# Attention block kernel: ones multiplied on TensorE from the start, early loads laid out by partition, square-root table loaded while x comes

## The edit

VectorE, not GpSimd, writes the tile of ones, as its first instruction; TensorE multiplies ones by ones nine times before the transposes, and does four more filler matmuls (`keep_busy`) after them, whose operands VectorE now writes while x is under way. ScalarE loads the square-root table before it waits for the statistics. The host lays out x, `w_q`, `w_k` and `w_v` by partition, so that each is one DMA with one run of bytes per partition (`w_k` and `w_v` took three each). The loads of context parts 1 and 2 wait for `w_k` and for part 0. The remainder `c1l` of chunk 0 moves from GpSimd to VectorE; ScalarE takes the high parts of chunk 1 before the keys of chunk 0 leave their bank; the preparation of the up projections is divided over two chunks.

```diff
--- before.py
+++ after.py
@@ -298,7 +298,7 @@
         fold_done, fold_out = sem("fold_done"), sem("fold_out")
         ln_ready, sd_ready, xn_ready, xt_done, xt_ready = (
             sem("ln_ready"), sem("sd_ready"), sem("xn_ready"), sem("xt_done"), sem("xt_ready"))
-        dchain = sem("dchain")
+        dchain, ones_ready = sem("dchain"), sem("ones_ready")
         qp_done, qh_ready, ql_ready = sem("qp_done"), sem("qh_ready"), sem("ql_ready")
         xc_done = sem("xc_done")
         whi, wlo = sem("whi"), sem("wlo")
@@ -454,8 +454,8 @@
 
         @block.sync
         def _(sp):
-            sp.dma_start(xs[:, :, :], x.rearrange("(t p) c -> p t c", p=P)).then_inc(x_in, 16)
-            sp.dma_start(wq[:, :, :], w_q.rearrange("(a p) n -> p a n", p=P)).then_inc(qw_in, 16)
+            sp.dma_start(xs[:, :, :], x).then_inc(x_in, 16)
+            sp.dma_start(wq[:, :, :], w_q).then_inc(qw_in, 16)
 
             def context_in(i):
                 a, b = RAW[i]
@@ -465,15 +465,12 @@
                                  ctxT[part * P:part * P + rows, a * CHUNK:b * CHUNK].rearrange(
                                      "p (c k) -> p c k", k=CHUNK)).then_inc(raw_in[i], 16)
 
-            def key_value_weights(i, w, arrived):
-                sp.dma_start(wraw[:, 2 * i, :], w[0:P, :]).then_inc(arrived, 16)
-                for half in range(2):
-                    sp.dma_start(wraw[64 * half:64 * half + REST, 2 * i + 1, :], w[P:D_CTX, :]).then_inc(arrived, 16)
-
-            key_value_weights(0, w_k, kw_in)
+            sp.dma_start(wraw[:, 0:2, :], w_k).then_inc(kw_in, 16)
             context_in(0)
-            key_value_weights(1, w_v, vw_in)
+            sp.dma_start(wraw[:, 2:4, :], w_v).then_inc(vw_in, 16)
+            sp.wait_ge(kw_in, 16)
             context_in(1)
+            sp.wait_ge(raw_in[0], 32)
             context_in(2)
             sp.dma_start(wimg[:, :, :], w_img.rearrange("(a p) n -> p a n", p=P)).then_inc(cw_in, 16)
             sp.dma_start(wprm[:, :, :], w_prompt.rearrange("(a p) n -> p a n", p=P)).then_inc(cw_in, 16)
@@ -520,29 +517,29 @@
         def _(pool):
             pool.memset(ident[:], 0.0).then_inc(const_ready, 1)
             pool.memset(mask[:], 0.0).then_inc(const_ready, 1)
-            pool.memset(ones[:], 1.0).then_inc(const_ready, 1)
             pool.memset(epst[:], EPS).then_inc(const_ready, 1)
             for e in range(E):
                 pool.memset(iota8[:, e:e + 1], float(e)).then_inc(const_ready, 1)
-            pool.wait_ge(const_ready, 4 + E)
+            pool.wait_ge(const_ready, 3 + E)
             pool.affine_select(out=ident[:, :], in_=ident[:, :], compare_op=ALU.not_equal, fill=1.0, base=0,
                                pattern=[[-1, P]], channel_multiplier=1).then_inc(const_ready, 1)
 
             pool.affine_select(out=mask[:, P:2 * P], in_=mask[:, P:2 * P], compare_op=ALU.is_ge, fill=NEG, base=0,
                                pattern=[[-1, P]], channel_multiplier=1).then_inc(const_ready, 1)
 
-            for c in range(NCH - 1):
+            for c in range(1, NCH - 1):
                 cols = slice(c * CHUNK, (c + 1) * CHUNK)
                 pool.wait_ge(chi, 2 * c + 1)
+                if c == 1:
+                    pool.wait_ge(c1lo, 1)
                 if c >= 2:
                     pool.wait_ge(crlo, c - 1)
                 pool.tensor_tensor(c1l[:, cols], raw[:, c, 0, :], c1h[:, cols].bitcast(F32),
                                    ALU.subtract).then_inc(c1lo, 1)
-                if c:
-                    pool.wait_ge(chi, 2 * c + 2)
-                    pool.wait_ge(c1lo, c + 1)
-                    pool.tensor_tensor(cr[REST:P, cols], raw[0:REST, c, 1, :], cr[0:REST, cols].bitcast(F32),
-                                       ALU.subtract).then_inc(crlo, 1)
+                pool.wait_ge(chi, 2 * c + 2)
+                pool.wait_ge(c1lo, c + 1)
+                pool.tensor_tensor(cr[REST:P, cols], raw[0:REST, c, 1, :], cr[0:REST, cols].bitcast(F32),
+                                   ALU.subtract).then_inc(crlo, 1)
 
             for n in SUMMED:
                 p, j = divmod(n, NU)
@@ -579,7 +576,7 @@
                 pool.tensor_tensor(part, whole, gate_up_pieces(0, gu_h, gt_h)[k][1].bitcast(F32),
                                    ALU.subtract).then_inc(gul, 1)
 
-        CONST = 6 + E
+        CONST = 5 + E
 
 
         @block.scalar
@@ -598,13 +595,14 @@
                 act.activation(xnT[:, ct, :], XT[ct][:, 0:T], ACT.Copy).then_inc(xt_ready, 1)
 
             act.wait_ge(const_ready, CONST)
+            load_table(ACT.Sqrt)
             ln_root(0)
             xt_copy(0, 0, xnT0)
             xt_copy(0, 1, xnT0)
 
             def weights_hi(i):
 
-                act.wait_ge((kw_in, vw_in)[i], 48)
+                act.wait_ge((kw_in, vw_in)[i], 16)
                 for k, w in enumerate(((wk1h, wkrh), (wv1h, wvrh))[i]):
                     act.activation(w[:, :], wraw[:, 2 * i + k, :], ACT.Copy).then_inc(whi, 1)
 
@@ -628,6 +626,8 @@
             weights_hi(0)
             context_hi(0)
             weights_hi(1)
+            queries_hi(0)
+            context_hi(1)
 
             def values_out(half, g):
                 a, b = VG[g]
@@ -657,9 +657,8 @@
 
             for c in range(NCH):
                 if c == 0:
-                    queries_hi(0)
                     keys_hi(0, c)
-                if c + 1 < NCH:
+                elif c + 1 < NCH:
                     context_hi(c + 1)
                 if c == 2:
                     queries_hi(1)
@@ -836,11 +835,16 @@
                     dve.tensor_scalar(xn[:, tt, :], src[:, tt, :], ag[:, tt, 0:1], rs[:, tt:tt + 1],
                                       ALU.subtract, ALU.mult).then_inc(xn_ready, 1)
 
+            dve.memset(ones[:], 1.0).then_inc(ones_ready, 1)
             for bd in (bdq, bdk, bdv):
                 dve.memset(bd[:], 0.0).then_inc(bd_zero, 1)
             link(dve.memset(gsel[:, :], 0.0))
             for r in range(4):
                 dve.memset(gsel[32 * r:32 * r + 1, :], 1.0).then_inc(gsel_ready, 1)
+            dve.wait_ge(const_ready, CONST)
+            dve.tensor_copy(eyer[:, :], ident[:, :]).then_inc(gsel_ready, 1)
+            dve.wait_ge(ones_ready, 1)
+            dve.tensor_scalar(negr[:, :], ones[:, :], -1.0 / XD, None, ALU.mult).then_inc(gsel_ready, 1)
             dve.wait_ge(x_in, 16)
             layernorm(0, xs, xn0)
             def weights_lo(i):
@@ -857,6 +861,9 @@
             def context_lo(c):
                 w = keys_of(c)
                 cols = slice(c * CHUNK, c * CHUNK + w)
+                if c == 0:
+                    dve.wait_ge(chi, 1)
+                    dve.tensor_tensor(c1l[:, cols], raw[:, c, 0, :], c1h[:, cols].bitcast(F32), ALU.subtract).then_inc(c1lo, 1)
                 dve.wait_ge(chi, 2 * c + 2)
                 rest = raw[0:REST, c, 1, :] if c < NCH - 1 else DEN[0:REST, 0:w]
                 dve.tensor_tensor(cr[REST:P, cols], rest, cr[0:REST, cols].bitcast(F32), ALU.subtract).then_inc(crlo_v, 1)
@@ -884,29 +891,26 @@
                 dve.wait_ge(pr_max, 4 * NCH * (p + 1))
                 dve.tensor_reduce(m4[:, p % 2, :], mx[:, :, :], AX_X, ALU.max).then_inc(top_ready, 1)
 
-            def up_projections():
-
-                dve.wait_ge(const_ready, CONST)
+            def up_projections(bds):
+
                 dve.wait_ge(up_in, 16 * 10)
-                for bd in (bdq, bdk):
+                for bd in bds:
                     for k in range(2):
                         dst = bd[:, :, 16:24].rearrange("p h (m two) -> p h m two", two=2)
                         src = bd[:, :, 8:16].rearrange("p h (m two) -> p h m two", two=2)
                         dve.tensor_copy(dst[:, :, :, k], src[:, :, :, 1 - k]).then_inc(bd_ready, 1)
-                dve.tensor_reduce(e24[:, :], ident[:, :].rearrange("p (r k) -> p k r", r=4)[:, 24, :], AX_X, ALU.max).then_inc(e24_ready, 1)
-                dve.tensor_copy(eyer[:, :], ident[:, :]).then_inc(gsel_ready, 1)
-                dve.tensor_scalar(negr[:, :], ones[:, :], -1.0 / XD, None, ALU.mult).then_inc(gsel_ready, 1)
-
+
+            dve.tensor_reduce(e24[:, :], ident[:, :].rearrange("p (r k) -> p k r", r=4)[:, 24, :], AX_X, ALU.max).then_inc(e24_ready, 1)
             for c in range(NCH):
                 if c + 1 == NCH - 1:
                     context_lo(c + 1)
-                if c == 6:
-                    up_projections()
                 keys_lo(0, c)
                 for k in range(4):
                     look_max(0, c, k)
                 if c in (1, 3):
                     queries_lo(c // 2)
+                if c in (5, 6):
+                    up_projections(((bdq,), (bdk,))[c - 5])
             pair_max(0)
             dve.wait_ge(misc_in, 32)
             dve.wait_ge(xn_ready, TT)
@@ -1170,8 +1174,13 @@
                         if i == TT - 1:
                             ins.then_inc(xt_done, 1)
 
+            pe.wait_ge(ones_ready, 1)
```

(15 more changed lines are left out.)

## What the kernel has to compute

```python
def layer(x, ctx_768, ...):
    x = x + xattn(layernorm(x), ctx_768)   # 8 heads of 64; keys: context, 64 prompt tokens, the 256 tokens of x
    x = x + attn(layernorm(x))             # 16 heads, latent projections, rotary, causal
    x = x + ffn(layernorm(x))              # base SwiGLU and 8 experts, top 2 by a router
    return x
# xattn: q = xn @ w_q; ctx = [context, prompt @ w_prompt, xn @ w_img]; k = ctx @ w_k; v = ctx @ w_v
#        softmax(q k^T / 8) v, then @ w_out + b_out
```

## Where the time went without the edit

| what | value |
|---|---|
| time, median of 3 runs | 435.96 us (435.26 to 436.57) |
| profiled execution's own time | 435.1 us |
| its span, first to last instruction | 433.1 us |
| PE busy | 413.1 us, 95% of the span |
| DVE busy | 323.4 us, 75% |
| ACT busy | 239.1 us, 55% |
| POOL busy | 177.2 us, 41% |
| chain that ended last | PE 89%, DVE 5%, ACT 3% |

### One profiled run, no edit

How to read it: one execution, slowest core, us unless ns; L and a number is a source line. 1 busy time by engine, 2 the same in 40 slices (tenths; PEclk the granted TensorE clock), 3 DMA queues, 4 the chain that set the end, 5 groups by cost and what they waited for, 6 DMA issues and landing times.

```text
span 433.1 us, 9025 instructions
## 1 busy us (share of the span) xinstructions
PE 413.1 (95%) x3573; PEld 334.9 (77%) x3573; DVE 323.4 (75%) x596; ACT 239.1 (55%) x451; POOL 177.2 (41%) x105
## 2 busy tenths in 40 slices
PE   3999999999999999999999899999899999999997
PEld 2788776666677787876676666477689999999997
DVE  4568647888976878758999667458359899998883
ACT  4566365555554455453455566524647867777651
POOL 2455103888846655727788678902300000000000
DMA  8990000000000000001000000499101645550000
GB/s 250 264 296 2 1 2 2 0 2 2 0 2 2 2 2 0 2 2 51 2 0 2 2 2 2 145 307 366 53 2 22 220 173 207 207 208 2 2 0 26
DMA packets 18921, 30.63 MB, mean 71 GB/s; under 512 B 2432, under 2 KB 14208, under 8 KB 18880
## 3 DMA queue, kind: packets, MB, share of 16 engines
q1 hardware_dynamic: 18752, 29.79, 21.4%
q0 software_dynamic: 128, 0.26, 0.3%
HBM read 29.79 MB, written 0.26 MB: 69 GB/s over the span
## 4 chain that ended last, share of the span: by engine, by line
PE 89%; DVE 5%; ACT 3%; issue 1%; DMA 1%; POOL 1%; DVEq 0%; POOLq 0%; ACTq 0%
PE bank L1330 14%; PE bank L1315 12%; PE bank L1224 11%; PE bank L1213 9%; PE bank L1544 6%; PE bank L1549 6%; PE bank L1545 5%; PE bank L1234 5%; PE bank L1567 3%; PE bank L1566 3%; PE bank L1569 2%; PE bank L1408 2%; PE bank L1180 1%; DVE ering L928 1%; DVE mx L881 1%
## 5 line engine op out<-in xcount | busy, mean ns | idle before, releaser
L881 DVE TENSOR_REDUCE mx<-bank 128x1 f32<-128x512 f32 (+1 forms) x144 | 87.6, 659 | 22.6 <-PE bank L1234 22.3
L928 DVE TENSOR_TENSOR ering<-bank,mb 128x512 f32<-128x512 f32 (+1 forms) x128 | 79.3, 664 | 23.9 <-PE bank L1315 19.2
L696 ACT ACTIVATE ering<-ering 128x512 f32<-128x512 f32 (+1 forms) x128 | 74.2, 614 | 26.3 <-DVE ering L928 26.2
L564 POOL TENSOR_TENSOR esum<-esum,ering 128x1024 f32<-128x1024 f32 (+1 forms) x32 | 74.4, 2324 | 15.4 <-ACT ering L696 12.9
L564 POOL TENSOR_TENSOR esum_odd<-esum_odd,ering 128x1024 f32<-128x1024 f32 (+1 forms) x26 | 61.0, 2346 | 28.0 <-ACT ering L696 26.6
L1330 PE MATMUL bank<-ering,v 128*64 128x256 f32 (+1 forms) x560 | 68.8, 386 | 2.0 <-ACT pvs L710 2.0
L1315 PE MATMUL bank<-qh,ks 64*128 64x256 f32 (+1 forms) x560 | 64.3, 289 | 0.9 <-DVE ering L928 0.8
L648 ACT ACTIVATE ks<-bank 128x512 fp32r<-128x512 f32 (+1 forms) x36 | 20.9, 580 | 75.3 <-PE bank L1224 75.3
L1330 PEld LDWEIGHTS bank<-ering,v 128*64 128x64 f32 (+1 forms) x560 | 37.2, 136 | 25.2 <-ACT ering L696 5.2
L1315 PEld LDWEIGHTS bank<-qh,ks 64*128 64x128 f32 (+1 forms) x560 | 48.0, 184 | 10.4 <-issue 7.9
L1544 PE MATMUL bank<-xh,gu_l 128*128 128x256 f32 x180 | 47.2, 284 | 0.0
(11 more groups left out here) (210 smaller groups left out, 880.4 us busy)
## 6 DMA issues: line engine op xcount, KB each, us to landing
wgu<-exp_wgu SPq DMA_DIRECT2D x8, 1408.0 KB, 6.7
wd<-exp_wd SPq DMA_DIRECT2D x8, 640.0 KB, 7.4
wdt_s<-wdT SPq DMA_DIRECT2D x3, 1024.0 KB, 9.6
raw<-ctxT SPq DMA_DIRECT2D x3, 512.0 KB, 7.4
wgu<-base_wgu SPq DMA_DIRECT2D x1, 1408.0 KB, 6.7
raw<-ctxT SPq DMA_DIRECT2D x5, 256.0 KB, 7.7
wd<-exp_wd SPq DMA_DIRECT2D x16, 64.0 KB, 7.1
wd<-base_wd SPq DMA_DIRECT2D x1, 640.0 KB, 9.0
```

Of the source, the lines that this page charges most:

```text
L564: pool.tensor_tensor(acc_e, acc_e, ering[n % RING][0:r, :, part, :], ALU.add).then_inc(summed, 1)
L696: act.activation(e, e, ACT.Exp, scale=XD ** -0.5).then_inc(e_ready, 1)
L881: dve.tensor_reduce(mx[:, k, c:c + 1], bank_at["look", p, c, k][:, 0:keys_of(c)], AX_X, ALU.max).then_inc(pr_max, 1)
L928: dve.tensor_tensor(ering[u % RING][0:r, h, 0:n, :], bank_at["scores", u, h][0:r, 0:n * T].rearrange("p (n t) -> p n t", n=n), top_of, ALU ...
```

## Timing with the edit

New time over old: 0.9901, so faster.

The changed kernel took 430.85 us (430.27 to 432.55, 4 runs) beside 435.61 us for the kernel before: a ratio of 0.9901, with an interval of 0.988 to 0.9923. Measured again on another chip it took 431.63 us beside 435.81 us, ratio 0.9907 (0.9893 to 0.9921). So it is faster by 4.2 to 4.8 us, about 1%.

The account below looks back on a forecast made before the run. The prediction took a serial chain from x's landing to chunk 1 at 19.19 us as the bound. Savings of 1.3 + 2.2 + 0.9 = 4.4 us, less 0.7 us, gave 432.3 us, between 431.0 and 434.0.

Parts of the forecast that it names:

- Where the kernel was bound: First 19 us: a serial chain from x's landing to chunk 1 at 19.19 us; time saved before 19 us should reach the end.
- The table load: Between statistics and square root: the load of 1.28 us moves under the wait for x, saving 1.3 us.
- The fillers: Queries, 5.66 us: ones multiplied from 1 us on bring TensorE to full speed, about 3.4 us, saving up to 2.2 us.
- The next limit: After the early queries: arrival of `w_v` and context part 1 limits next, so 0.7 us is taken off the sum.
- Chunk 1's wait: Before chunk 1 at 19.19 us: earlier high parts remove about 0.9 us of idle TensorE, if context part 1 lands in time.
- The other side: Fillers delay the transposes, the clock is low again by the queries, delayed context loads hold chunk 1 at 19 us: about 436 us.

## Review

### Why the prediction was right in direction and size, and where its terms were off

**The cause.** The kernel is faster by 4.2 us (435.81 to 431.63 us) mainly because the serial chain from x to the queries is shorter. With both the fillers and the early table load taken out the kernel took 434.06 us; with the fillers alone out 432.91 us; with both in 431.63 us. So the table is worth 1.15 us and the fillers 1.28 us, together 2.4 of the 4.2 us. The remaining 1.7 us are the order of work and idle time removed later: putting the high parts of chunk 1 back behind the keys of chunk 0, with one remainder back on GpSimd, cost 0.92 us (432.55 us), and from chunk 3 to the second pair of heads the traces show 37.18 us before and 36.69 us after, 0.49 us less. The division of the up projections accounts for those 0.49 us by the trace; no run took it out alone. These parts sum to 3.8 of 4.2 us, and the rest is within the scatter of executions. The sum is a rough one: the table was priced with the fillers out, the order with both in, and the run without fillers and table stood on another chip (kernel before 435.76 us there). The new layout and order of the loads shows no worth by itself: with the old loads the kernel took 431.74 us.

**Where the kernel was bound: right.** The prediction held that microseconds saved before the start of chunk 1 reach the end. Chunk 3 and the span show it: chunk 3 started at 28.08 us before, and at 26.09 and 25.17 us in two traces of the change, with spans of 433.1, 430.6 and 429.7 us. The 0.9 us between the two traces of the change go through whole.

**The table load, 1.28 us foreseen: right.** The root began at 4.14 us in place of 5.54, and the part was worth 1.15 us in time. The Trainium skill, page "ScalarE: Activation LUTs", section "What ACT_TABLE_LOAD costs", gives about 1283 ns for a load, and every load here shows 1.28 us; the drain of about 1380 ns that it adds to each switch is not seen, the first root starting 0.01 us after the load ended.

**The fillers, 2.2 us foreseen: right in the queries, 1.28 us in the time.** They were meant to have TensorE at its full pace when the queries start and to bring these from 5.66 to 3.4 us. The queries took 3.77 us, and 5.99 us with the fillers taken out, so 2.2 us were saved in them. All but the first of their sixteen records last 0.38 us, where nine of them last 0.63 us without the fillers: the low pace is gone from the queries. What is above 3.4 us is the estimate's own: sixteen records at one every 0.215 us are 3.44 us, to which the longer first record adds about 0.15 us and the end of the last about 0.17 us. In the time, though, taking the fillers out cost only 1.28 us. Taking the whole saving in the queries for a saving on the chain was too much, because the chain left the queries: in two traces of the change chunk 0 waited 1.10 and 0.83 us for remainders that hung on loads, and in the first chunk 2 waited for context part 2. The 0.7 us that the prediction set aside for such a limit nearly covers this: 2.2 - 0.7 is 1.5 us, and 1.28 us were measured.

The prediction read 4 and later 6 records in a microsecond from its rows. These are counts of records that touch a window; by their starts the records come at 2.3 and 4.65 in a microsecond, one every 0.43 and every 0.215 us, and the 4.7 that it reckoned with is the second of these. It also noted a granted clock of 1.00 throughout, and the column PEclk reads 1.00 over the queries of the change and of the kernel without fillers as well. But these two traces hold no clock entry for the start of the kernel, that of the kernel before holds none at all, and the column reads 1.00 there all the same. The first entry at 1.00, the 2.4 GHz level, begins at 7.17 us in the first trace of the change, at 6.79 us in the second, and at 11.99 us without the fillers, just where the records become short. The page "TensorE: Matmul & The Clock Gate" of the Trainium skill, section "What's actually happening", has the array's clock set by how busy the engine has lately been; the traces agree, as the clock rose about 5 us sooner when TensorE began at 1.06 us with the fillers than at 5.61 us without them. In the first trace the rise came 0.15 us after the queries had begun, and their first record is the only long one; a later rise would have left more of them at the low pace. No run tried another number of fillers.

**The next limit, 0.7 us taken off: right in kind, wrong in its loads.** The prediction named `w_v` and context part 1. In the change the remainders of `w_v` held TensorE's weight load for 0.31 us and part 1 held nothing. What held chunk 0 was `w_k`, landing at 8.4 us (6.8 us after its issue) and part 0 at 9.7 us; what held chunk 2 was part 2, which is issued only when part 0 has landed and came at 18.13 us. Where it landed 0.94 us sooner, chunk 2 started 0.94 us sooner. With the 512 KB of `w_v` not loaded at all these waits were gone from the trace and chunk 2 started at 19.61 us, but the median fell by only 0.24 us; the average cost of the landings stays open. So does what sets them: with the loads of the change but without the fillers, `w_k` took 5.1 and 4.6 us to land in two traces and part 2 came at 15.28 and 15.19 us. Whether the fillers hold the loads up, or these executions were quick, no run shows.

**Chunk 1's wait, 0.9 us foreseen: right.** From the start of chunk 0 to that of chunk 1 it was 5.15 us before and 4.53 us after (11.89 to 16.42), of which 0.31 us are the wait for the remainders of `w_v`; without fillers and early table, where that wait does not come, it was 4.22 us. Putting the order back cost 0.92 us.

**Left out: 0.5 us.** The prediction did not count the up projections, whose division over two chunks is in the same diff. By luck it made up for part of what the fillers did not bring, and without it the measured gain would have been nearer to the 3.7 us foreseen.

**The other side** that the prediction named, fillers that delay the transposes, did not come: the transposes began at 5.27 us, right after the first half of x was scaled, and the queries began 0.15 us after ScalarE's copy ended, as before (0.14 us). The predicted 432.3 us stands between the change and the kernel without fillers; the two medians of the change, 430.85 and 431.63 us, lie just under and inside its range.

### What to carry to other kernels

Take a saving on a serial chain as far as the next thing that the same work waits for: before counting 2 us for faster queries, read when the loads that chunk 0 also needs land, and cut the gain there. A function table and a stretch of throw-away matmuls fit into the time in which the first input is under way, and here each was worth over 1 us. Where a clock column reads full, compare the lengths of equal records before believing it: here they were 0.63 and 0.38 us under the same 1.00. To tell what a part of a bundled change is worth, take it out of the changed kernel rather than add it to the old one, and then take out two together: parts that hide behind each other show only so.

### What the runs showed of the hardware

- The pace of TensorE's records changed by a factor of two early in the kernel (one query record of 256 columns every 0.43, then every 0.215 us), at the moment at which the trace's clock entry at the 2.4 GHz level begins. With the first matmul at 1.06 us in all five traces with fillers, that moment lay between 4.32 and 7.17 us; with the first matmul at 5.61 and 6.74 us it lay at 11.99 and 13.64 us.
- A load's time to land moved widely under one and the same program of loads. `w_k`, one transfer of 512 KB with part 0 and `w_v` issued right behind it, took 6.8, 6.5 and 6.1 us in three traces with fillers and 5.1 and 4.6 us in two without; with the fillers and no load of `w_v` it took 4.8 us. As three transfers the pieces took 4.1 to 4.7 us each, and in the old loads with fillers all three had landed 5.8 us after the first issue.
- The landing of the same load in the same kernel moved by 0.9 us between two executions (context part 2: 18.13 and 17.19 us), and the span moved by as much.
- One remainder (64 x 512) took VectorE 1.34 to 1.42 us while GpSimd worked on another, and 0.69 us with GpSimd idle.
